# Loading both transpositions of a spectral filter chunk by chunk, and writing attention tokens in row order

## What was changed

The DRAM copy of the first transposition is laid out by spectrum column, so that `store_columns` writes 768-byte pieces and `load_columns` reads long rows of one token line each. A chunk here is every seventh row of the image, and its two loads for each of three regions of columns are issued as soon as its store has landed. The regions lie in `xn`, in `x_cols` and in a `colin` of 24 columns; there is no double buffer. In the second transposition `load_rows` of a chunk is issued by the SyncE queue behind that chunk's store; only the last half of the last chunk is left to ScalarE. `rowin` is now a part of `xn`. Warm matmuls are 10 ahead of `dft2`, 8 at the end of the stage (new) and 3 ahead of `inv2`, in place of 14, 0 and 14. The normalised tokens are written to `xn` in row order by `leave2`, and `attend` reads them contiguously. GpSimd sets the row of ones of `xn` again.

```diff
-SPREAD_WAIT, TURN_WAIT = 25, 14
+SPREAD_WAIT, TURN_WAIT, REST_WAIT, ROWS_WAIT = 25, 10, 8, 3
...
+        colin = sb("colin", [128, W - 2 * SHARE, HF])
+        shared = [tile[:, 0:SHARE * HF].rearrange("p (f h) -> p f h", h=HF) for tile in (s.xn, s.x_cols_tile)]
+        columns = [(shared[0], 0, SHARE), (shared[1], SHARE, SHARE), (colin, 2 * SHARE, W - 2 * SHARE)]
...
+        def store_columns(eng, n):
+            dram = s.turn_dram[0]
+            for part in range(2):
+                dst = bass.AP(dram.tensor, dram.offset + (part * W + n * NB2) * W * HF,
+                              [(HF, W), (W * HF, NB2), (1, HF)])
+                eng.dma_start(dst, rowf[n % R][part * RI:part * RI + W, :, :]).then_inc(rowf_stored[n % R], 16)
+
+        def load_columns(eng, n, r):
+            dram = s.turn_dram[0]
+            tile, first, count = columns[r]
+            for part in range(2):
+                a = tile[part * RI + n:part * RI + n + 1, 0:count, :].rearrange("p f h -> p (f h)")
+                src = bass.AP(dram.tensor, dram.offset + ((part * W + n * NB2) * W + first) * HF,
+                              [(W * HF, NB2), (1, count * HF)])
+                eng.dma_start(bass.AP(a.tensor, a.offset, [(NC2 * a.ap[0][0], NB2), *a.ap[1:]]), src).then_inc(
+                    columns_loaded[r], 16)
+
+        def load_rows(eng, n, part):
+            dram = s.turn_dram[1]
+            for parity in range(2):
+                src = bass.AP(dram.tensor, dram.offset + ((part * RI + parity) * KHP + FIRST[n]) * C,
+                              [(C, KEPT[n]), (2 * KHP * C, W // 2), (1, C)])
+                at = part * RI + parity * KHP + FIRST[n]
+                eng.dma_start(s.rowin[at:at + KEPT[n], :, :], src).then_inc(s.rows_moved, 16)
...
             def _(sp):
                 for n in range(NC2):
+                    for i in range(3):
+                        moved(sp, ("dft1", n, i))
+                    store_columns(sp, n)
+                    if n == 0:
+                        sp.wait_ge(gaps_clear, len(columns))
+                    else:
+                        sp.wait_ge(rowf_stored[(n - 1) % R], 32 * ((n - 1) // R + 1))
+                        for r in range(len(columns)):
+                            load_columns(sp, n - 1, r)
+                sp.wait_ge(rowf_stored[(NC2 - 1) % R], 32 * ((NC2 - 1) // R + 1))
+                for r in range(2):
+                    load_columns(sp, NC2 - 1, r)
+                full(sp, ("dft2", SHARE // NB2 - 1, 3))
+                for n in range(NC2):
+                    sp.wait_ge(colout_stored[n % R], 16 * (n // R + 1))
+                    load_rows(sp, n, 0)
                     if n + 1 < NC2:
...
+                        load_rows(sp, n, 1)
...
-                            w = twice[0:C + 1, n * NB2 + 2 * i + e, :]
+                            w = twice[0:C + 1, (2 * i + e) * NC2 + n, :]
...
                 down(NC2 - 1)
+                take(pe, "rest")
+                stay_warm(nc, s, ps("rest"), REST_WAIT)
...
-                for n in range(NC2):
-                    load_rows(act, n)
+                act.wait_ge(colout_stored[(NC2 - 1) % R], 16 * ((NC2 - 1) // R + 1))
+                load_rows(act, NC2 - 1, 1)
...
                     take(pe, ("inv2", n))
+                    if n == 0:
+                        stay_warm(nc, s, ps(("inv2", n)), ROWS_WAIT)
+                        pe.wait_ge(s.rows_moved, 64 * NC2)
...
-                    nc.tensor.matmul(ps(("attend", n))[0:C, 0:CH], allw[:, :], rows_of(s.xn[0:C + 1, :], n - NCH),
+                    nc.tensor.matmul(ps(("attend", n))[0:C, 0:CH], allw[:, :], s.xn[0:C + 1, (n - NCH) * CH:(n - NCH + 1) * CH],
...
-                    nc.scalar.activation(chunk(s.xn, n), ps(("normal2", n))[0:C, 0:CH],
+                    nc.scalar.activation(s.xn[0:C, :].rearrange("p (y x) -> p y x", x=W)[:, :, n * NB2:(n + 1) * NB2],
+                                         ps(("normal2", n))[0:C, 0:CH].rearrange("p (x y) -> p y x", y=H),
                                          ACT.Copy).then_inc(emptied(("normal2", n)), 1)
```

More of the change, by code:

```diff
@@ L71 @@
             for n in range(1, NC2)]
+SHARE = 2 * NB2
+HOME_FROM = [0, 2, 4]
 HALVES = [[f for f in chunk if f < KH] for chunk in SPECTRA]
@@ L1402, in filter_products @@
         keys += (spec[n + 1] if n + 1 < NC2 else []) + back[n] + ([("down", n - 1)] if n else [])
-    keys += [("down", NC2 - 1)]
+    keys += [("down", NC2 - 1), "rest"]
     return keys
@@ L1423, in filter_layer @@
         rowf = [sb(f"rowf{i}", [128, NB2, HF]) for i in range(R)]
-        colin = [sb(f"colin{i}", [128, NB2, HF]) for i in range(R)]
+        colin = sb("colin", [128, W - 2 * SHARE, HF])
+        shared = [tile[:, 0:SHARE * HF].rearrange("p (f h) -> p f h", h=HF) for tile in (s.xn, s.x_cols_tile)]
+        columns = [(shared[0], 0, SHARE), (shared[1], SHARE, SHARE), (colin, 2 * SHARE, W - 2 * SHARE)]
         spec = hid
@@ L1429, in filter_layer @@
         mirrored = [sb(f"mirrored{i}", [128, 2, HF]) for i in range(R)]
-        gaps_clear, impulse, padded = sem("gaps_clear"), sem("impulse"), sem("padded")
-        turn_first = sem("turn_first")
+        gaps_clear, impulse = sem("gaps_clear"), sem("impulse")
         rowf_stored = [sem(f"rowf_stored{i}") for i in range(R)]
-        colin_loaded = [sem(f"colin_loaded{i}") for i in range(R)]
+        columns_loaded = [sem(f"columns_loaded{r}") for r in range(len(columns))]
         colout_stored = [sem(f"colout_stored{i}") for i in range(R)]
-        local = [gaps_clear, impulse, padded, turn_first, *rowf_stored, *colin_loaded, *colout_stored]
@@ L1438, in load_columns @@
[L1438 to L1456, removed]
+        local = [gaps_clear, impulse, *rowf_stored, *columns_loaded, *colout_stored]
@@ L1460, in _ @@
             def _(pool):
-                for i in range(R):
-                    nc.gpsimd.memset(colin[i][:], 0.0).then_inc(gaps_clear, 1)
-                pool.wait_ge(gaps_clear, R)
+                for r, (tile, _, _) in enumerate(columns):
+                    nc.gpsimd.memset(tile[:, :, :], 0.0).then_inc(gaps_clear, 1)
+                    pool.wait_ge(gaps_clear, r + 1)
             @block.sync
             def _(sp):
-                sp.wait_ge(gaps_clear, R)
-                sp.dma_start(s.turn_dram[1][:, KH:KHP, :], colin[0][:, 0:KHP - KH, 0:C]).then_inc(padded, 16)
@@ L1469, in _ @@
                 for n in range(NC2):
-                    if n + 1 < NC2:
[L1471 to L1480, removed]
@@ L1481, in _ @@
-                for i in range(R):
-                    sp.wait_ge(rowf_stored[i], 16 * ((NC2 - i + R - 1) // R + (2 if i == (NC2 - 1) % R else 0)))
-                sp.wait_ge(padded, 16)
-                for n in range(NC2):
-                    if n >= R:
-                        full(sp, ("dft2", n - R, 3))
-                    load_columns(sp, n)
+                    for i in range(3):
[7 more added lines that the diff above has]
+                            load_columns(sp, n - 1, r)
@@ L1521, in dft2 @@
                             stay_warm(nc, s, ps(key), TURN_WAIT)
[L1522 to L1525, removed]
+                        if i == 0 and n in HOME_FROM:
+                            pe.wait_ge(columns_loaded[HOME_FROM.index(n)], 32 * NC2)
                         for e in range(2):
                             f = n * NB2 + 2 * i + e
+                            tile, first, _ = columns[min(f // SHARE, 2)]
                             last = nc.tensor.matmul(ps(key)[:, e * HF:(e + 1) * HF], k["m2"][:, f * 128:(f + 1) * 128],
-                                                    colin[n % R][:, 2 * i + e, :], start=True, stop=True)
+                                                    tile[:, f - first, :], start=True, stop=True)
                         last.then_inc(filled(key), 1)
@@ L1577, in _ @@
                         if n >= R and i == 0:
-                            act.wait_ge(rowf_stored[n % R], 16 * (n // R))
+                            act.wait_ge(rowf_stored[n % R], 32 * (n // R))
                         nc.scalar.activation(rowf[n % R][:].rearrange("p n h -> p (n h)")[
@@ L1581, in _ @@
                                 emptied(("dft1", n, i)), 1)
+                act.wait_ge(rowf_stored[(NC2 - 1) % R], 32 * ((NC2 - 1) // R + 1))
+                load_columns(act, NC2 - 1, 2)
                 def imaged(n):
@@ L1717, in late_layers @@
         hq_pool, hq_act, hq_dve = sem("hq_pool"), sem("hq_act"), sem("hq_dve")
+        ones_back = sem("ones_back")
         gram, gram_k = sb("gram", [C + 1, C + 1]), sb("gram_k", [C + 1, C])
         kv, kvw, allw = sb("kv", [C, C]), sb("kvw", [C, C]), sb("allw", [C + 1, C])
-        local = [act1_ready, lifted, added, hq_pool, hq_act, hq_dve, s.rows_first, *s.rows_loaded]
+        local = [act1_ready, lifted, added, hq_pool, hq_act, hq_dve, s.rows_moved, ones_back]
         on_pool, on_act, on_dve = 0, 1, 2
@@ L1747, in _ @@
```

(24 more changed lines are left out.)

## What the kernel has to compute

```python
# layer 2, the filter: x is [B, N=3136, C=96], H = 192
h = jnp.einsum('bnc,hc->bnh', x, w1)
h = jax.nn.relu(_bn(h, bn1_gamma, bn1_beta, bn1_mean, bn1_var))
X = jnp.fft.fft(h, axis=1, norm='ortho')
xr = jax.nn.relu(X.real * rd - X.imag * idg + rb)
xi = jax.nn.relu(X.imag * rd + X.real * idg + ib)
y = jnp.fft.ifft(xr + 1j * xi, axis=1, norm='ortho').real.astype(jnp.float32)
o = jnp.einsum('bnh,ch->bnc', y, w2)
return _bn(o, bn2_gamma, bn2_beta, bn2_mean, bn2_var)

# layer 3, attention without a softmax, so that K^T V is one small matrix
attn = jnp.einsum('bhnd,bhmd->bhnm', q, k) * D ** (-0.5)
y = jnp.einsum('bhnm,bhmd->bhnd', attn, v)
return y.transpose(0, 2, 1, 3).reshape(B, N, E) @ Wff + bff
```

## Where the time went without the edit

| what | before |
|---|---|
| time, median of 3 runs (lowest to highest) | 551.32 us (549.12 to 552.28) |
| the profiled execution's own time | 548.75 us |
| its span on the slowest core, core 3 | 547.0 us |
| TensorE matmul busy, share of the span | 478.0 us, 87% |
| VectorE busy | 288.8 us, 53% |
| ScalarE busy | 159.4 us, 29% |
| warm matmuls in the whole span (of TensorE's busy time) | 53.5 us, 162 of them |
| granted TensorE clock, mean of core 3 | 0.909 |

### Its profile

How to read it: one execution, slowest core, us unless ns; L and a number is a source line. 1 busy time by engine, 2 the same in 40 slices (tenths; PEclk the granted TensorE clock), 3 DMA queues, 4 the chain that set the end, 5 groups by cost and what they waited for, 6 DMA issues and landing times. The chain is left out here.

```text
span 547.0 us, 7415 instructions; the slowest of 8 cores (539.8 to 547.0 us)
## 1 busy us (share of the span) xinstructions
PE 478.0 (87%) x2813; PEld 366.1 (67%) x2813; DVE 288.8 (53%) x600; ACT 159.4 (29%) x320; POOL 52.8 (10%) x41
## 2 busy tenths in 40 slices
PE   2899989999999877598999997999799549889993
PEld 1488778767889644147887766775799437676661
DVE  3698799656864351632224256540343005994667
ACT  4420212310202121145111133232122202982475
POOL 6200430000000000060300001000000000210011
PEclk9999998999999989697587997999999859999568
DMA  8800001702253542147920610235763130000002
GB/s 228 276 2 1 0 0 27 204 26 86 60 170 111 144 132 65 50 118 212 323 109 1 148 30 11 116 128 199 159 138 80 59 87 0 2 1 1 0 14 77
DMA packets 33479, 49.19 MB, mean 90 GB/s; under 512 B 6164, under 2 KB 29124, under 8 KB 32516
## 3 DMA queue, kind: packets, MB, share of 16 engines
q1 hardware_dynamic: 28596, 45.92, 29.0%
q10 hardware_dynamic: 4848, 2.80, 1.9%
HBM read 30.39 MB, written 18.32 MB: 89 GB/s over the span
## 5 line engine op out<-in xcount | busy, mean ns | idle before, releaser
L512 PE MATMUL psum<-stream_high,wconv_high 128*98 128x392 f32 (+1 forms) x248 | 81.5, 329 | 0.0
L512 PE MATMUL psum<-stream_high,wconv_low 128*98 128x392 f32 (+1 forms) x248 | 80.4, 324 | 0.0
L512 PE MATMUL psum<-stream_low,wconv_high 128*98 128x392 f32 (+1 forms) x248 | 80.4, 324 | 0.0
L160 PE MATMUL psum<-small_consts 128*128 128x320 f32 x162 | 53.5, 482 | 24.5 <-PEq L2115 14.1
L160 PEld LDWEIGHTS psum<-small_consts 128*128 128x128 f32 x162 | 33.0, 212 | 38.8 <-issue 19.5
L512 PEld LDWEIGHTS psum<-stream_high,wconv_high 128*98 128x98 f32 x248 | 41.8, 169 | 6.1 <-issue 2.2
L553 PE MATMUL psum<-band,vt 112*32 112x336 f32 (+6 forms) x312 | 40.4, 644 | 5.9 <-DMA band<-image 5.9
L512 PEld LDWEIGHTS psum<-stream_low,wconv_high 128*98 128x98 f32 x248 | 41.9, 169 | 3.9
L512 PEld LDWEIGHTS psum<-stream_high,wconv_low 128*98 128x98 f32 x248 | 41.6, 168 | 4.1
L553 PEld LDWEIGHTS psum<-band,vt 112*32 112x32 f32 x312 | 22.1, 129 | 23.5 <-issue 19.8
L1751 POOL CAST hq<-act 128x448 fp8e5<-128x448 f16 x14 | 10.3, 736 | 191.2 <-DVE act L1956 180.3
(11 more groups left out here) (265 smaller groups left out, 847.1 us busy)
## 6 DMA issues: line engine op xcount, KB each, us to landing
band<-image SPq DMA_DIRECT2D x30, 224.0 KB, 3.8
image<-prob SPq DMA_DIRECT2D x12, 392.0 KB, 4.3
turn<-rowf SPq DMA_DIRECT2D x6, 768.0 KB, 3.3
colin<-turn SPq DMA_DIRECT2D x12, 336.0 KB
m<-m_in SPq DMA_DIRECT2D x1, 3584.0 KB, 20.3
band<-image SPq DMA_DIRECT2D x12, 176.0 KB, 3.6
ma<-ma_in SPq DMA_DIRECT2D x1, 1856.0 KB, 25.3
band<-taps_in SPq DMA_DIRECT2D x1, 1372.0 KB, 12.9
```

What stands on the lines that cost most here:

```text
L160: nc.tensor.matmul(out[:, 0:WARM_COLS], s.k["ident"][:, :], s.small_consts[:, 0:WARM_COLS], start=True, stop=True)
L512: last = nc.tensor.matmul(ps(key)[0:2 * TAPS, 0:2 * pairs * QV], wconv[w][:, first:first + 2 * TAPS], rows if pairs == QC else rows[:, :, ...
```

## A guess before measuring

TensorE was taken to set the end of the span at three places, by waiting, spinning warm or running slow matmuls. First transposition, second transposition and attention: 551.3 - 2.5 - 17 - 5 = 527 us, range 520 to 534.

## Timing with the edit

The kernel now needs 0.81% less time.

The changed kernel takes 546.82 us against 551.44 us (medians), a ratio of 0.9919 (95% interval 0.9903 to 0.9935): 4.6 us faster, where 24 us were forecast. Two of its twelve executions show a lower granted clock on one die and took 561.75 and 566.51 us; the ratio leaves them out. The profiled execution took 549.32 us, its slowest core 547.5 us; the other cores need 533.9 to 546.0.

What follows compares the result with a forecast made beforehand.

Steps and rivals of the forecast that it cites:

- the first transposition: Wait before the column products: second chunk starts near 387 instead of 389.41 us; counted as 2.5 us gained.
- The step that failed: First transposition: only the last chunk is still to be loaded when its store lands; first product up to 1 us later.
- way to a slower kernel: Row products: 768-byte stores beside loads saturate the DMA, six chunks stretch by 5 us each, about 557 us; slower 0.03.
- The second transposition: Before the inverse products: fewer ScalarE loads and warm pairs, first product near 438 instead of 455.21 us; 17 us, largest term.
- the three warm pairs: Second transposition, ahead of the first inverse product: three warm pairs take about 1.6 us; 14 pairs took 10.44.
- The attention: Token matmuls at the end: contiguous reads and a higher clock together counted as 5 us gained.
- The contiguous reads: Attention: three strided matmul pairs, 1.7 us each, take half or less; VectorE's 0.98 us addition sets the pace; 2 us.
- The clock: Attention: if slow matmuls caused the fall to 0.50, full clock gives 4 to 5 us more, limited by VectorE's work.

## Afterwards

### Why the prediction was wrong

The forecast was 527 us, the result 546.8. The direction was right. The main cause of the missing 20 us is the first transposition: it was to give 2.5 us and costs 17. With it alone put back as it was before, and the rest left as changed, the kernel takes 529.6 us.

**The step that failed.** The prediction said that afterwards only the last chunk is still to be loaded when its store lands, so that the first column product comes at most 1 us later than before. That takes for granted that stores and loads of the six chunks before keep pace with the row products. They do not: when the last row product had started on core 1, the store of its chunk was still 12 us away, and no load of the last three chunks had been issued. Over the cores the last store lands 17.0 us after the last row product instead of 4.1, and the first column product follows after 7.6 us instead of 4.0; together these make up the 16.6 us. The prediction had the backlog as its way to a slower kernel, 5 us a chunk, gave slower a chance of 0.03, and counted neither the issues nor the bytes of a step; 1.1 to 1.9 us a chunk beyond the row products' 5.2 were enough.

**What limits it.** First the issue. Eight transfers a chunk take SyncE's queue 6.9 us on core 1: 0.5 us for each of two stores, 0.6 for each of six loads, and 1.9 more for the first loads behind the two scattered stores. Averaged over all chunks the step is 6.5 us in the median of the cores. With half of the columns left out of every load it stayed at 6.5; with three of the loads on ScalarE's queue it fell to 5.7; with two loads a chunk instead of six it fell to 5.2 and no longer limited. Most of this could have been had from the kernel before, where ScalarE issues 16 loads in 10.40 us: at 0.65 us each, eight issues are 5.2 us, already the whole time of a chunk's row products. The 1.9 us more could not be read there.

Then, just beneath, the transfers. With two loads a chunk the stretch was still 22.1 us, since a store took 7 to 9 us to land beside loads of 8 rows. With half of the columns left out as well it was 13.7. With all columns, but 16 rows a load, the last store landed 3.9 us sooner, which fits loads of 8 rows that occupy only half of the 16 DMA engines (0.54 busy while only such loads ran); that kernel was no faster, because its last chunk, written into 8 neighbouring partitions behind two more loads, then took 17.3 us to come in instead of 8.3. The remaining 5.5 us between 13.7 and the 8.2 of the old form were not taken apart.

The stage must now move 9.6 MB ahead of the first column product. Before, it was 5.5 MB of stores in long rows, at up to 406 GB/s (354 to 355 us on core 3), and half a chunk of loads; the other loads ran under 47 us of column products and cost 2.4 us once. The changed kernel moves its 9.6 MB in the 53 us from the first store to the first column product, 180 GB/s on average. The change moved loads from where they were hidden to where they are not.

**The second transposition** was forecast at 17 us and gave 13: the issue of 16 loads and most of the warm products are gone, as said. Two sizes were off. The last store was taken to land in 2 us and takes 3.9 in the median of the cores, while SyncE's queue still issues loads; that these hold it up is argued, not tested. And the three warm pairs were counted at 1.6 us, the price at full clock; after 3.7 us of idle time they run at a granted clock of 0.50 and take 3.5 us (core 1).

**A cost not seen** is GpSimd's memset of the row of ones. The prediction does not mention it. It runs 2.87 us beside a VectorE operation in fp16 from SBUF to SBUF that takes 0.32 to 0.55 us elsewhere, and that operation is on the path: TensorE waits 2.2 us for it on every core. The stretch that holds it grew from 45.2 to 49.7 us. On the two cores that keep full clock it is 47.7, so the stall itself is 2.5 us; the rest is half clock, which on six of eight cores follows the stall, and which on three of them was also still there from the second transposition when the stretch began. With the memset left out the stretch is 45.2 us on six cores and 46.7 on two. The Trainium skill, SBUF — State Buffer, section "Who interferes with whom", names the mechanism: an exclusive lock of the port pair that VectorE in a two-port mode shares with GpSimd, so that the second to start waits for the first one's end. The trace agrees: VectorE starts 0.14 us after the memset and ends 0.14 us after it. Which mode VectorE was in no row shows.

**The attention** was forecast at 5 us and gave 10.5. The contiguous reads are as said, 0.8 us a pair against 1.7, but they were counted for three of the seven chunks, 2 us; read with the stride again, all seven cost 4 us on cores that hold their clock. The clock was the other under-sized term: 4 to 5 us, cut to 3 on the supposition that VectorE's 4.5 us a chunk would limit the rest. On cores that lose their clock the strided reads cost 10 to 11 us, so the fall is worth 6 to 7. The reads make it likely, not certain: with them it came on four of eight cores, and before the change on seven; in the eight profiles with contiguous reads on none.

That the kernel with the first transposition put back comes within 3 us of 527 is in part luck: the attention gave 5.5 us more than forecast, the second transposition 4 less, and the memset cost 4.5 that nobody had counted. The stretches sum to -3.5 us, the medians of the runs to -4.6.

### What to carry to other kernels

Before loads are moved forward to run behind their stores, add up both: the issues of one step on their queue, and its bytes at the rate that the trace shows for such pieces, each against the time of the step; and ask whether the loads were hidden where they were. A dependence on all chunks turns a small shortfall in each step into one exposed sum. When an experiment moves the total the wrong way, split its stretch before the theory is dropped: with 16 rows a load the last store landed 3.9 us sooner, and the last chunk's loads took 9 us more. A memset on GpSimd is not free merely because GpSimd is idle: look at what VectorE does at that moment.

### What the runs showed of the hardware

- The first pair of loads issued behind two stores of 448 pieces took about 1.9 us longer (3.1 against 1.25 us for a pair), with full and with half bytes alike.
- Two loads of 8 rows of 43 KB each into 8 neighbouring partitions moved 56 GB/s, 5.2 us a row; into 8 partitions seven apart they moved 117 GB/s, 1.8 us a row (medians of eight cores each, the last loads of the stage).
- From 360 to 380 us the kernel with loads of 16 rows kept the DMA engines 0.94 busy at 247 GB/s, the one with loads of 8 rows 0.67 busy at 235 (one core each): a much busier mean moved hardly more bytes.
- A memset of one partition, 3136 elements, took GpSimd 2.87 us, and a VectorE operation that started 0.14 us after it took as long instead of 0.32 to 0.55, on all eight cores.
- One matmul over 448 columns of fp32 tokens read with a stride of 224 bytes started 0.82 us after the one before it, read contiguously 0.37, both at full clock.
